# Products of a zeroed tile on TensorE, before the first tokens' turns and in the tail of the first attention

## The chip, the cores and the metric

The kernel runs on one core of one Trainium2 chip. The metric is the device time of one execution in microseconds (us). The engines named below are TensorE (PE in the rows; PEld is its weight load), VectorE (DVE), ScalarE (ACT), GpSimd (POOL) and SyncE (SP), which issues the transfers.

## The reference

Two layers act on x of shape (8, 256, 512): eight batches of 256 tokens. Each layer is an attention over a context of 256 tokens and then a feed-forward, both on the normalised x and both added to it.

```
x = x + L0_xattn(layernorm(x), ctx)   # 16 heads of 32, causal, softmax
x = x + L0_ffn(layernorm(x))          # activations to 8 bits, weights to -1/0/1, silu between
x = x + L1_xattn(layernorm(x), ctx)   # 16 heads, latent context, rotary tables
x = x + L1_ffn(layernorm(x))          # 8 experts, the best 2 of each token
```

The change lies in the first attention, L0_xattn: `qp = q @ Wq.T`, keys and values from `ctx @ Wkv.T`, `attn = softmax(qh kh / sqrt(32))` under a causal mask, and `(attn @ vh) @ Wout.T`.

## The kernel before, in words

x stays on chip for the whole program as 16 tiles of 128 tokens by 512. The layers are four blocks of instructions, one after the other; at the end of a block all engines meet in a barrier. Each engine has its own list of instructions, which it works off strictly in the order written, and semaphores between them.

In the first attention (`layer0_attention`), every float32 operand of a product is split into a high and a low part, and one product becomes three on TensorE (`products`, L44 to L46: high by low, low by high, high by high). ScalarE writes the high part, VectorE the low part (L744 for the turned tokens, L752 for queries and keys, L869 for wq, L786 for the values' product).

TensorE's order is a list of steps, made by `steps_of_layer0` out of tables. A batch has four slots, one for each group of four heads. The kinds of step are

- `S`: the scores of a slot (L374), with the mask added (L377, L378), into the PSUM tile `s`;
- `lnt`: turn (transpose) 128 normalised tokens (`turn_y`, L388);
- `proj`: queries and keys of a slot, 15 products of 256 columns (`project`);
- `v`: values; `T`: turn the probabilities (`turn_probs`, L425 and L420), in three pieces TY, TZ and TX;
- `pv`: the product of probabilities and values (`weigh_values`, L436 and L441);
- `out`: the output projection (`project_out`), 12 products of 512 columns each;
- `xt`: turn the first quantised tokens for the feed-forward; `mean`: a sum over the weights.

The program begins with `BEGIN0` (lnt0, lnt1, proj0, proj1), then the first batch (`FIRST0`), then `STEPS0` for the others, and ends with `END0`, which finishes the last two slots and the output of the last batch.

Every piece but the scores gets one of four PSUM banks, in turn, by its number in the list (`bank_of`). Before it writes, `take_bank` waits until the piece four places earlier, which held the bank, has been read.

At the start, VectorE waits for the first x tiles, takes their statistics, GpSimd makes the inverse deviations, VectorE writes the normalised first 256 tokens (L865) and signals `y0_ready`, for which TensorE's first turn waits. ScalarE and VectorE meanwhile split wq, of which the first `proj` needs all.

Of the kernel before, what the change touches and what calls it, by code (L numbers as in the profile page):

```python
# [13 lines left out]
BF16 = mybir.dt.bfloat16  # L14
# [5 lines left out]
P = 128  # L20
B, S, D = 8, 256, 512
# [137 lines left out]
def pool_deviations(pool, mv, rstd, var, sq, power, tiles, scale=1.0):  # L159
# [21 lines left out]
          ["S1", "proj0", "proj1", "T0"],  # L181
          ["S2", "v0", "pv0", "proj2", "T1"],
          ["S3", "lnt0+", "lnt1+", "v1", "pv1", "proj3", "T2"]]
END0 = ["pv2'", "T3'", "pv3'", "xt0", "out0'", "out1'"]
MEANS0 = {(2, 1): ["S1", "pv3'", "proj1", "out0'", "mean0", "T0"], (5, 2): ["S2", "v0", "out1'", "pv0", "mean1", "proj2", "T1"]}
BANKS0 = 4

# [1 line left out]
def steps_of_layer0():  # L189

    for x in BEGIN0:
        yield x.rstrip("0123"), 0, int(x[-1])
    for b in range(B + 1):
        slots = [END0] if b == B else FIRST0 if b == 0 else STEPS0
        for n, slot in enumerate(slots):
            for x in MEANS0.get((b, n), slot):
                kind, i = x.rstrip("'~+0123"), int(x.strip("'~+")[-1])
                own = b + (1 if kind in ("proj", "v") or "~" in x else 0) + (2 if "+" in x else 0) - (1 if "'" in x else 0)
                if kind == "xt":
                    own = 0  # L200
                if not 0 <= own < B:
                    continue
                if kind == "mean":
                    own = 0
                for part in (("TY", "TZ", "TX") if kind == "T" else (kind,)):
                    yield part, own, i


def layer0_attention(nc, io, X, mv, rstd, ident, identb, store, w1, w2, w_mean, early):
    SCALE = float(HD0) ** -0.5  # L210
    with Memory(nc, "a") as m:
# [30 lines left out]
            return flat[:, at:at + width]  # L242

        y = store.place("y0", 26, [P, TPB, D])
        early_xq, early_xqT, early_s1 = early
        early_yr = store.place("early_yr", 27, [P, D])
        early_amax, early_unit, early_scale = (m.sb(n, [P, TPB]) for n in ("early_amax", "early_unit", "early_scale"))
# [16 lines left out]
        s = m.ps("s", [P, 4, D])  # L264
# [17 lines left out]
        with m.block() as block:  # L282
# [55 lines left out]
            def _(pe):  # L338
                def take_bank(piece):

                    if piece in held_by:
                        kind, b, i = held_by[piece]
                        slot = b * 4 + i
                        if kind == "lnt":
                            pe.wait_ge(y_lo, b * TPB + i + 1)
                        elif kind == "proj":
                            pe.wait_ge(proj_lo, slot + 1)
                        elif kind == "v":
                            pe.wait_ge(v_moved, b * TPB + i + 1)
                        elif kind == "pv":  # L350
                            pe.wait_ge(c_lo, slot + 1)
                        elif kind == "out":
                            pe.wait_ge(added, b * TPB + i + 1)
                        elif kind == "mean":
                            pe.wait_ge(limit_ready, i + 1)
                        elif kind == "TX":
                            pe.wait_ge(k1_copied, slot + 1)
                        else:
                            pe.wait_ge(k0_copied, 2 * slot + (1 if kind == "TY" else 2))
                    return work[bank_of[piece]]  # L360
# [93 lines left out]
                def add_sums(i, out):  # L454
                    pe.wait_ge(ones_ready, 1)
                    pe.wait_ge(w_summed, i + 1)
                    pe.matmul(out[:, 0:1], ones[:, :], total[:, i:i + 1], start=True, stop=True).then_inc(crossed, 1)

                def turn_early_tokens(out):
# [3 lines left out]
                                            identb[:, :])  # L463
                    last.then_inc(early_turned, 1)

                for kind, b, i in steps:
                    if kind == "S":
                        scores(b, i)
                        continue
                    out = take_bank((kind, b, i))  # L470
                    if kind == "lnt":
                        turn_y(b, i, out)
                    elif kind == "proj":
                        project(b, i, out)
                    elif kind == "v":
                        values(b, i, out)
                    elif kind == "pv":
                        weigh_values(b, i, out)
                    elif kind == "out":
                        project_out(b, i, out)  # L480
                    elif kind == "mean":
                        add_sums(i, out)
                    elif kind == "xt":
                        turn_early_tokens(out)
                    else:
                        turn_probs(kind, b, i, out)
# [245 lines left out]
            def _(dve):  # L732
# [115 lines left out]
                def first_statistics(i):  # L848
                    dve.wait_ge(x_in[i], DMA)
                    for tile in range(*loads[i]):  # L850
                        dve.bn_stats(first_stats[:, tile, :], X[:, tile, :])

                def measure(b):
# [3 lines left out]
                        dve.bn_aggr(mv[:, tile, :], first_stats[:, tile, :])  # L857
                    dve.drain().then_inc(measured, 1)

                first_statistics(0)  # L860
                first_statistics(1)
                measure(0)
# [1180 lines left out]
```

## Time and profile before

| | us |
|---|---|
| median of 3 runs | 1048.42 |
| lowest, highest | 1047.9, 1051.86 |
| the profiled execution | 1051.89 |
| its span, first to last instruction | 1050.0 |
| busy in it: TensorE | 983.9 |
| VectorE | 756.1 |
| ScalarE | 646.6 |
| GpSimd | 330.4 |

The profile is one execution. Its times count from the first instruction of the span. A timeline row says when a group of like instructions started, how long it took from the start of its first to the end of its last, and in brackets how long the engine had rested before it and what ended the rest. Ends of products overlap the start of the next ones, so the cost of one in a stream is read from start to start. The granted clock is a share of the full 2.4 GHz of TensorE; 0.50 is 1.2 GHz. The first attention takes from 0 to about 288.7 us, the first feed-forward begins at 289.0.

### The profile page before, as it was taken

What the parts mean: (1) busy time and instruction counts of PE and PEld (TensorE: products, weight loads), DVE (VectorE), ACT (ScalarE), POOL (GpSimd) and SP (SyncE); (2) the same over time, 40 slices, a digit from 0 to 9 for tenths busy, and PEclk for the clock granted to TensorE, in tenths of its full rate; (3) what the DMA queues carried; (4) which work ended last, traced back from release to release, by engine and by line L of the source; (5) the groups of instructions that cost most, each with busy time, mean ns of one, the idle gap of its engine ahead of it and who ended that gap; (6) DMA issues with size and microseconds to landing.
All of it is one profiled execution on the core that took longest, in us unless ns stands there. A gap on an engine that the chain in (4) does not pass through costs nothing. (4 is left out here: it accounts for less than half of the span.)

```text
span 1050.0 us, 20159 instructions
## 1 busy us (share of the span) xinstructions
PE 983.9 (94%) x7516; PEld 774.3 (74%) x7516; DVE 756.1 (72%) x1645; ACT 646.6 (62%) x1701; POOL 330.4 (31%) x385
## 2 busy tenths in 40 slices
PE   5889999998789999789999999999999999999886
PEld 5678888886545554457888888888888888888775
DVE  5768988876678997266667767667776767777566
ACT  4578888786477887455455545545554554555475
POOL 5766777464544330520020020200102010001671
PEclk9899999998999999989999999999999999999999
DMA  8130121000093000620000000000000000000013
GB/s 280 57 121 2 47 87 42 1 2 2 1 267 114 1 1 1 221 61 1 1 22 1 1 22 1 21 1 1 21 1 22 1 2 1 2 1 1 2 41 121
DMA packets 20129, 41.82 MB, mean 40 GB/s; under 512 B 1216, under 2 KB 4544, under 8 KB 19520
## 3 DMA queue, kind: packets, MB, share of 16 engines
q1 hardware_dynamic: 20032, 40.53, 11.6%
q8 instruction: 61, 1.00, 0.4%
q14 instruction: 36, 0.29, 0.1%
HBM read 36.33 MB, written 4.19 MB: 39 GB/s over the span
## 5 line engine op out<-in xcount | busy, mean ns | idle before, releaser
L1565 ACT ACTIVATE c_h<-c_bank_b 128x512 fp32r<-128x512 f32 x64 | 38.3, 598 | 158.8 <-PE c_bank_b L1477 158.8
L668 POOL TENSOR_TENSOR a_probs<-a_probs,a_inv 128x256 f32<-128x256 f32 (+1 forms) x128 | 110.0, 887 | 69.5 <-DVE a_inv L772 69.2
L1579 ACT ACTIVATE probs<-c_score,c_neg_max 128x256 f32<-128x256 f32 x256 | 119.2, 480 | 9.8 <-DVE c_neg_max L1659 9.7
L528 ACT ACTIVATE a_probs<-a_s,a_neg_max 128x128 f32<-128x128 f32 (+1 forms) x256 | 104.4, 436 | 27.5 <-DVE a_neg_max L760 27.3
L1649 DVE TENSOR_TENSOR c_l<-c_bank_b,c_h 128x512 fp32r<-128x512 f32 x64 | 44.3, 692 | 104.3 <-ACT c_h L1565 104.3
L44 PE MATMUL c_acc<-VO_h,c_l 128*128 128x512 f32 x256 | 101.7, 397 | 1.4 <-DVE c_l L1649 1.4
L46 PE MATMUL c_acc<-VO_h,c_h 128*128 128x512 f32 x256 | 100.6, 393 | 0.0
L1570 ACT ACTIVATE c_pT_h<-c_turn 128x512 fp32r<-128x512 f32 x128 | 69.7, 597 | 50.3 <-PE c_turn L1467 50.3
L45 PE MATMUL c_acc<-VO_l,c_h 128*128 128x512 f32 x256 | 100.0, 391 | 0.0
L1298 POOL TENSOR_TENSOR c_ctx_raw<-c_ctx_raw,c_table 128x1024 f32<-128x1024 f32 x8 | 19.0, 2380 | 231.8 <-PE c_bank_b L1477 215.0
L1654 DVE TENSOR_TENSOR c_pT_l<-c_turn,c_pT_h 128x512 fp32r<-128x512 f32 x128 | 81.7, 679 | 1.4 <-ACT c_pT_h L1570 1.4
L1659 DVE TENSOR_REDUCE c_neg_max<-c_score 128x2 f32<-128x512 f32 x128 | 81.7, 680 | 0.8
L1667 DVE TENSOR_SCALAR probs<-probs,c_inv 128x256 f32<-128x256 f32 x256 | 75.6, 358 | 5.0
L44 PE MATMUL c_bank_a<-c_yT_h,A_l 128*128 128x256 f32 x256 | 77.1, 301 | 0.0
L161 POOL TENSOR_SCALAR c_var<-g_mean_var 128x2 f32<-128x2 f32 x7 | 1.6, 226 | 228.3 <-DVEq L1680 228.3
L46 PE MATMUL c_bank_a<-c_yT_h,A_h 128*128 128x256 f32 x256 | 72.4, 283 | 0.0
L45 PE MATMUL c_bank_a<-c_yT_l,A_h 128*128 128x256 f32 x256 | 71.9, 281 | 0.0
L1467 PE MATMUL c_turn<-g_ident,probs 128*128 128x128 f32 x512 | 69.5, 279 | 0.0
L760 DVE TENSOR_REDUCE a_neg_max<-a_s 128x2 f32<-128x256 f32 (+1 forms) x128 | 63.4, 547 | 5.5 <-PE a_s L378 5.2
L1645 DVE TENSOR_TENSOR c_qk_l<-c_bank_a,c_qk_h 128x512 fp32r<-128x512 f32 x64 | 43.9, 687 | 23.8 <-ACT c_qk_h L1561 23.8
L1467 PEld LDWEIGHTS c_turn<-g_ident,probs 128*128 128x128 f32 x512 | 55.1, 141 | 7.8 <-DVE probs L1667 0.3
L1067 PE MATMUL b_down<-w,b_hqT 128*128 128x512 bf16 x256 | 57.9, 379 | 1.5 <-ACT b_hqT L1084 1.5
(281 smaller groups left out, 2939.7 us busy)
## 6 DMA issues: line engine op xcount, KB each, us to landing
w_raw<-in_w SPq DMA_DIRECT2D x8, 1024.0 KB, 5.5
wq<-in_wq SPq DMA_DIRECT2D x1, 4096.0 KB, 22.9
c_ctx_raw<-in_ctx SPq DMA_DIRECT2D x8, 512.0 KB, 3.5
wo<-in_wo SPq DMA_DIRECT2D x1, 4096.0 KB, 13.7
out<-g_x SPq DMA_DIRECT2D x16, 256.0 KB, 2.1
g_x<-in_x SPq DMA_DIRECT2D x7, 512.0 KB, 7.3
wq_raw<-in_wq SPq DMA_DIRECT2D x4, 256.0 KB, 5.0
a_ctx_raw<-in_ctxT SPq DMA_DIRECT2D x8, 128.0 KB, 2.8
```

The costliest lines, as they stand in the source:

```text
L44: pe.matmul(out, ll, rh, start=start and n == 0, stop=False)
L45: pe.matmul(out, lh, rl, start=False, stop=False)
L46: last = pe.matmul(out, lh, rh, start=False, stop=stop and n == len(pairs) - 1)
L528: last = act.activation(probs[i % 2][:, 2 * pair + j, at], s[:, 2 * pair + j, at], ACT.Exp, bias=neg_max[:, pair, q, j:j + 1], accum_out=s ...
L668: last = pool.tensor_tensor(p, p, inv[:, pair, q, :].unsqueeze(2).broadcast_to([P, 2, (q + 1) * P]), ALU.mult)
L760: last = dve.tensor_reduce(neg_max[:, pair, q, :], s[:, 2 * pair:2 * pair + 2, q * P:(2 * q + 1) * P], AX.X, ALU.max, negate=True)
L1467: last = pe.transpose(turn[k][:, hq * P:(hq + 1) * P], probs[p % 2][:, hq, k * P:(k + 1) * P], ident[:, :])
L1570: act.activation(pT_h[:, k, :], turn[k][:, :], ACT.Copy).then_inc(turn_hi, 1)
L1579: last = act.activation(probs[p % 2][:, i, :], score[h][:, t, :], ACT.Exp, bias=neg_max[:, i:i + 1], accum_out=sums[:, i:i + 1])
L1654: dve.tensor_tensor(pT_l[:, k, :], turn[k][:, :], f32(pT_h[:, k, :]), ALU.subtract).then_inc(turn_lo, 1)
L1659: dve.tensor_reduce(neg_max[:, 2 * h:2 * h + 2], score[h][:, :, :], AX.X, ALU.max, negate=True).then_inc(maxed, 1)
L1667: last = dve.tensor_scalar(probs[p % 2][:, i, :], probs[p % 2][:, i, :], inv[:, i:i + 1], None, ALU.mult)
```

## The change

A tile `blank` of 128x512 in bf16 is set to zero by VectorE as its first instruction. `fill(out, n)` multiplies it n times by its own first 128 columns. TensorE waits for the zeros and then does 24 such products before its first step, into the first quarter of the score tile `s`. A new step `fill0` stands first in `END0` and does 12 of them into the bank that the rotation gives it. Nothing reads what they write; each starts afresh (start and stop set).

```diff
--- before.py
+++ after.py
@@ -181,7 +181,7 @@
           ["S1", "proj0", "proj1", "T0"],
           ["S2", "v0", "pv0", "proj2", "T1"],
           ["S3", "lnt0+", "lnt1+", "v1", "pv1", "proj3", "T2"]]
-END0 = ["pv2'", "T3'", "pv3'", "xt0", "out0'", "out1'"]
+END0 = ["fill0", "pv2'", "T3'", "pv3'", "xt0", "out0'", "out1'"]
 MEANS0 = {(2, 1): ["S1", "pv3'", "proj1", "out0'", "mean0", "T0"], (5, 2): ["S2", "v0", "out1'", "pv0", "mean1", "proj2", "T1"]}
 BANKS0 = 4
 
@@ -196,7 +196,7 @@
             for x in MEANS0.get((b, n), slot):
                 kind, i = x.rstrip("'~+0123"), int(x.strip("'~+")[-1])
                 own = b + (1 if kind in ("proj", "v") or "~" in x else 0) + (2 if "+" in x else 0) - (1 if "'" in x else 0)
-                if kind == "xt":
+                if kind in ("xt", "fill"):
                     own = 0
                 if not 0 <= own < B:
                     continue
@@ -242,6 +242,8 @@
             return flat[:, at:at + width]
 
         y = store.place("y0", 26, [P, TPB, D])
+        blank, blanked = m.sb("blank", [P, D], BF16), m.sem("blanked")
+        FILL = (24, 12)
         early_xq, early_xqT, early_s1 = early
         early_yr = store.place("early_yr", 27, [P, D])
         early_amax, early_unit, early_scale = (m.sb(n, [P, TPB]) for n in ("early_amax", "early_unit", "early_scale"))
@@ -353,6 +355,8 @@
                             pe.wait_ge(added, b * TPB + i + 1)
                         elif kind == "mean":
                             pe.wait_ge(limit_ready, i + 1)
+                        elif kind == "fill":
+                            pass
                         elif kind == "TX":
                             pe.wait_ge(k1_copied, slot + 1)
                         else:
@@ -463,6 +467,13 @@
                                             identb[:, :])
                     last.then_inc(early_turned, 1)
 
+                def fill(out, n):
+
+                    for _ in range(n):
+                        pe.matmul(out[:, :], blank[:, 0:P], blank[:, :], start=True, stop=True)
+
+                pe.wait_ge(blanked, 1)
+                fill(s[:, 0, :], FILL[0])
                 for kind, b, i in steps:
                     if kind == "S":
                         scores(b, i)
@@ -480,6 +491,8 @@
                         project_out(b, i, out)
                     elif kind == "mean":
                         add_sums(i, out)
+                    elif kind == "fill":
+                        fill(out, FILL[1])
                     elif kind == "xt":
                         turn_early_tokens(out)
                     else:
@@ -857,6 +870,7 @@
                         dve.bn_aggr(mv[:, tile, :], first_stats[:, tile, :])
                     dve.drain().then_inc(measured, 1)
 
+                dve.memset(blank[:, :], 0.0).then_inc(blanked, 1)
                 first_statistics(0)
                 first_statistics(1)
                 measure(0)
```

At the start of the program, TensorE's list was this (work is the PSUM bank, y the normalised tokens):

```order
L388 MATMUL a_work0<-g_ident,y0_74 128x128 [waits a_y0_ready,a_ident_in]
L388 MATMUL a_work0<-g_ident,y0_74 128x128 x3
L388 MATMUL a_work1<-g_ident,y0_74 128x128 [waits a_y0_ready,a_ident_in]
L388 MATMUL a_work1<-g_ident,y0_74 128x128 x3
L44 MATMUL a_work2<-a_yT_h0,wq0_l_62 128x256 [waits a_wq_lo,a_y_lo]
L45 MATMUL a_work2<-a_yT_l0,wq0_h_61 128x256
```

and is now this, the line numbers being those of the changed kernel:

```order
L473 MATMUL a_s<-a_blank 128x512 [waits a_blanked]
L473 MATMUL a_s<-a_blank 128x512 x23
L392 MATMUL a_work0<-g_ident,y0_74 128x128 [waits a_y0_ready,a_ident_in]
L392 MATMUL a_work0<-g_ident,y0_74 128x128 x3
L392 MATMUL a_work1<-g_ident,y0_74 128x128 [waits a_y0_ready,a_ident_in]
L392 MATMUL a_work1<-g_ident,y0_74 128x128 x3
L44 MATMUL a_work2<-a_yT_h0,wq0_l_62 128x256 [waits a_wq_lo,a_y_lo]
```

The 24 products stand before the turns and wait for the zeros alone; the turns keep their wait.

In the tail of the last batch, from the last turns of slot 2 (probs0) on, TensorE's list was

```order
L420 MATMUL a_work2<-g_ident,a_probs0 128x128 [waits a_normed,a_k1_copied]
L420 MATMUL a_work2<-g_ident,a_probs0 128x128 x3
L436 MATMUL a_work3<-a_pT,V0_1_79 32x256 [waits a_k0_copied,a_c_lo]
L436 MATMUL a_work3<-a_pT,V0_1_79 32x256 x3
L441 MATMUL a_work3<-a_pT,V0_1_79 32x128 [waits a_k1_copied]
L441 MATMUL a_work3<-a_pT,V0_1_79 32x128 x3
L425 MATMUL a_work0<-g_ident,a_probs1 128x128 [waits a_normed,a_k0_copied]
L425 MATMUL a_work0<-g_ident,a_probs1 128x128 x3
L425 MATMUL a_work1<-g_ident,a_probs1 128x128 [waits a_normed,a_k0_copied]
L425 MATMUL a_work1<-g_ident,a_probs1 128x128 x3
L420 MATMUL a_work2<-g_ident,a_probs1 128x128 [waits a_normed,a_k1_copied]
L420 MATMUL a_work2<-g_ident,a_probs1 128x128 x3
```

and is now

```order
L424 MATMUL a_work2<-g_ident,a_probs0 128x128 [waits a_normed,a_k1_copied]
L424 MATMUL a_work2<-g_ident,a_probs0 128x128 x3
L473 MATMUL a_work3<-a_blank 128x512 [waits a_c_lo]
L473 MATMUL a_work3<-a_blank 128x512 x11
L440 MATMUL a_work0<-a_pT,V0_1_79 32x256 [waits a_k0_copied]
L440 MATMUL a_work0<-a_pT,V0_1_79 32x256 x3
L445 MATMUL a_work0<-a_pT,V0_1_79 32x128 [waits a_k1_copied]
L445 MATMUL a_work0<-a_pT,V0_1_79 32x128 x3
L429 MATMUL a_work1<-g_ident,a_probs1 128x128 [waits a_normed,a_k0_copied]
L429 MATMUL a_work1<-g_ident,a_probs1 128x128 x3
L429 MATMUL a_work2<-g_ident,a_probs1 128x128 [waits a_normed,a_k1_copied]
L429 MATMUL a_work2<-g_ident,a_probs1 128x128 x3
```

The 12 products stand between the turns of slot 2 and its product with the values, in bank 3 with the wait (c_lo) that the values' product had. The pieces behind them have moved on by one bank, and with it the waits for the bank: the turns of slot 3 (probs1) begin in bank 1 and end in bank 3, where only the fill was before.

## Rows read from the trace of the kernel before

**Rows 1.** The page: TensorE's busy time and share, and its granted clock in 40 slices.
```profile
PE 983.9 (94%) x7516; PEld 774.3 (74%) x7516; DVE 756.1 (72%) x1645; ACT 646.6 (62%) x1701; POOL 330.4 (31%) x385
...
PEclk9899999998999999989999999999999999999999
```

**Rows 2.** Timeline of TensorE, 8 to 18 us: start, length, engine, line, [rest before].
```profile
8.91 1.94 PE L388 MATMUL a_work<-g_ident,y 128*128 128x128 f32 x8 [8.91 <-DVE y L865]
...
12.42 0.58 PE L44 MATMUL a_work<-a_yT_h,wq_l 128*128 128x256 f32 x1 [1.57 <-DVE a_yT_l L744]
...
15.79 0.41 PE L44 MATMUL a_work<-a_yT_h,wq_l 128*128 128x256 f32 x1
...
16.37 0.28 PE L44 MATMUL a_work<-a_yT_h,wq_l 128*128 128x256 f32 x1
...
17.63 0.28 PE L46 MATMUL a_work<-a_cT_h,wkv_h 128*128 128x256 f32 x1
...
17.84 0.33 PE L374 MATMUL a_s<-a_qk_h,a_qk_l 32*128 32x128 f32 x4
```

**Rows 3.** Busy time in one stretch: busy (count), granted clock, DMA share, GB/s.
```profile
12.40:16.20 3.80, 3.78 (x17) 1.00 1.00 353
```

**Rows 4.** Timeline of VectorE, 7 to 22 us.
```profile
7.76 1.00 DVE L865 TENSOR_SCALAR y<-g_x,g_mean_var,g_rstd 128x512 f32<-128x512 f32 x2 [2.70 <-POOLq L172]
...
8.68 2.49 DVE L869 TENSOR_TENSOR wq_l<-wq_raw,wq_h 128x512 fp32r<-128x512 f32 x4
...
11.09 1.28 DVE L744 TENSOR_TENSOR a_yT_l<-a_work,a_yT_h 128x512 fp32r<-128x512 f32 x2
...
19.59 1.94 DVE L760 TENSOR_REDUCE a_neg_max<-a_s 128x2 f32<-128x256 f32 x4
```

**Rows 5.** Timeline of TensorE: 16 products of 512 columns at the full level.
```profile
289.00 3.61 PE L1058 MATMUL b_up<-w,early_xqT 128*128 128x512 bf16 x16 [1.05 <-PEq L282]
```

**Rows 6.** Timelines of TensorE: rests before the work named.
```profile
35.73 0.33 PE L374 MATMUL a_s<-a_qk_h,a_qk_l 32*128 32x128 f32 x4 [1.72 <-ACT a_probs L528]
...
45.17 0.66 PE L420 MATMUL a_work<-g_ident,a_probs 128*128 128x128 f32 x4 [1.96 <-DVE a_c_l L786]
...
294.31 1.04 PE L1058 MATMUL b_up<-w,b_xqT 128*128 128x512 bf16 x4 [1.47 <-ACT b_xqT L1099]
...
1041.02 0.50 PE L44 MATMUL d_up<-d_wu_h,d_g_l 128*128 128x512 f32 x1 [2.56 <-DVE d_g_l L1946]
```

**Rows 7.** Timeline of TensorE, 270 to 283 us.
```profile
270.05 1.09 PE L425 MATMUL a_work<-g_ident,a_probs 128*128 128x128 f32 x8
...
276.17 1.08 PE L436 MATMUL a_work<-a_pT,V 128*32 128x256 f32 x8 [4.60 <-ACT a_pT L539]
...
277.00 0.69 PE L441 MATMUL a_work<-a_pT,V 128*32 128x128 f32 x8
...
277.61 1.80 PE L425 MATMUL a_work<-g_ident,a_probs 128*128 128x128 f32 x8
...
280.19 0.64 PE L436 MATMUL a_work<-a_pT,V 128*32 128x256 f32 x8 [0.34 <-ACT a_pT L539]
...
280.63 0.42 PE L441 MATMUL a_work<-a_pT,V 128*32 128x128 f32 x8
...
282.11 0.47 PE L44 MATMUL a_work<-wo_h,a_c_l 128*128 128x512 f32 x1 [0.72 <-DVE a_c_l L786]
```

**Rows 8.** Busy time and granted clock of TensorE in two more stretches.
```profile
276.00:277.00 1.00, 0.83 (x9) 0.50 0.00 0
...
1002.00:1006.00 4.00, 4.00 (x32) 1.00 0.00 0
```

**Rows 9.** Timeline of VectorE, 272 to 281 us.
```profile
272.56 0.43 DVE L786 TENSOR_TENSOR a_c_l<-a_work,a_c_h 128x256 fp32r<-128x256 f32 x1 [0.22 <-ACT a_c_h L547]
...
279.89 0.69 DVE L779 COPY a_pT<-a_work 128x512 f32<-128x512 f32 x1 [1.12 <-PE a_work L420]
```

**Rows 10.** Timeline of GpSimd, 274 to 278 us.
```profile
274.47 3.18 POOL L668 TENSOR_TENSOR a_probs<-a_probs,a_inv 128x256 f32<-128x256 f32 x4
```

## The prediction

> **What bounds the kernel now.** I read the page first. TensorE is busy 94% of a span of 1050.0 us, and the row of its granted clock is nearly all nines [rows 1]. So the kernel is bound by TensorE over long stretches, and a change that adds products there can pay only where the engine rests anyway. Then I read the timelines around the two places of the change.
>
> At the start TensorE does nothing until 8.91 us, turns the first tokens (8 transposes, 1.94 us), rests 1.57 us, and begins the first projections at 12.42 [rows 2]. Look at the spacing: the 15 products of 256 columns of projection 0 take from 12.42 to 15.79, 0.225 us each, and from 16.37 to 17.63 there are 11, 0.115 each. That is one level of the clock and then twice that, 1.2 and then 2.4 GHz. The column of the granted clock says 1.00 for 12.4 to 16.2 all the same [rows 3]; it plainly has no record before the first rise, and the spacing has to be read there instead.
>
> In the tail of the first attention TensorE rests 4.60 us, until 276.17, and works on at 0.50 of the clock [rows 7, 8]. The products of values and the turns that follow are twice as long as the same work a little later or earlier: 1.08 us against 0.64 for L436, 1.80 against 1.09 for L425.
>
> **The first part: 24 products at the start.** They add nothing that the program waits for if they end before the first tokens are ready, since TensorE has no other work. VectorE's memset of 128x512 in bf16 stands before its first statistics, whose data it otherwise waits for until about 3.4 us, and I cost it at nothing; if that cover went, it would be some 0.2 us. The products start at about 1.0 us, an estimate from the first engine rows near 0.7. One product of 512 columns costs 0.215 us at the full level (16 in 3.61 us from 289.00, less the tail of the last) [rows 5], and so 0.43 at the half level. So the 24 take 5.2 us if all ran full and 10.3 if none did. They start low. In the projections the clock rose 3.8 us after dense work began. With the same delay, 9 products run low and 15 at full: 1.0 + 3.8 + 3.2 = 8.0 us, before the 8.91 of the turns. A rise 3 us later ends them at 9.5. Even that is hidden, since the turns then take about half as long and the next engine in the chain is late anyway: VectorE works without a gap from 7.76 through the low halves of wq until 11.17, and only then takes up the low halves of the turned tokens, which end at 12.37 [rows 4]. The projections at 12.42 wait for those and not for TensorE. So their start does not move, whatever the turns gain.
>
> What can be gained is the level of the clock from 12.42 on. If it were full there, the 30 products of projections 0 and 1 would end at 12.42 + 30 x 0.1145 = 15.85 in place of about 17.75, and the scores would start 1.9 us earlier than 17.84. VectorE's statistics between the two low halves take some of that back, and I put the first maxima at 17.9 in place of 19.59 [rows 4], a gain of 1.7.
>
> But between the faster turns (8.91 to about 9.95) and 12.42 TensorE would rest 2.5 us. What do rests of that kind do in this trace? I went through every rest of TensorE above 1.9 us that began at the full level. There are nine, the first ending at 45.17 and the last at 1041.02 [rows 6]. (At 35.73 it fell after one of only 1.72 us, with another of 0.72 shortly before.) After six of them the clock was at half soon after work had begun again (45.17, 59.02, 248.65, 276.17, 444.74 and 1008.46; 0.50 in 276 to 277 us, for example), and after three it stayed at 1.00 (426.89, 1000.93 and 1041.02: 1.00 in 1002 to 1006) [rows 6, 8]. Where it fell, it fell between 0.3 us before and 1.8 us after the work resumed, and came back only after some microseconds of work (low from before 276.17, full again at 280.19, for example [rows 7]). A fall within that time of 12.42 gives the projections some 0.1 to 1.8 us of full clock first, which is 0 to 0.9 us gained, and a rise a little later than the 16.2 of now, which takes up to 0.8 us back. I take a gain of 0.3, with ends of -0.2 and 1.7 for this part.
>
> The Trainium skill (TensorE: Matmul & The Clock Gate, Part 4, PE-mode transpose) says that transposes do not count as activity for the clock in the way of products. By that rule the turns would not break the rest, which would be from 8.0 to 12.42, and the fall would be near certain; without it, two in three. The eight turns from 8.91 were followed by products at the half level, which agrees but does not separate the two.
>
> **The second part: 12 products in the tail.** The list of steps gives the fill a PSUM bank as it gives one to every piece. It takes the bank of the values' product before, and so waits until VectorE has written that low half, at 272.56 + 0.43 = 272.99 [rows 9]. The pieces behind it move one bank on. They then wait for copies of the piece one earlier or later, all of which their own operands wait for already, so this costs nothing. The 12 products run from 273.05 to 273.05 + 12 x 0.215 = 275.65, before the copy that L436 waits for is made, at 276.17 [rows 7]. The rest of 4.60 us becomes one of about 1.5 (271.57 to 273.05) and one of 0.5. That is shorter than any of the nine above; one of 1.47, ending at 294.31, left the clock at 1.00 [rows 6]; the fall after 1.72 warns that it is not far off. I expect the full level to hold.
>
> Then the chain goes: L436 and L441, 0.44 + 0.36 in place of 0.83 + 0.61 (starts of 276.17, 277.00 and 277.61 against 280.19, 280.63 and the turns after) [rows 7]. The turns of the last probabilities start at 276.97, but their second half waits for GpSimd, which ends at 277.65 (274.47 + 3.18) [rows 10]. That is what becomes late next. Second half 277.70 to 278.17, last turns until 278.77 instead of 279.85, where VectorE copies them [rows 9]: 1.08 us gained. The copy is the last wait of L441 at 280.63, and the output projection at 282.11 follows it through one high and one low half that do not change [rows 7]. 24 products of that projection, the addition and the barrier run as before. So this part gives 1.1 us; its ends are 0 (the clock falls all the same) and 1.7 (TensorE's own saving of 0.39 + 0.25 + 0.7 there, and some in the last values' product and after, if the clock would otherwise have stayed low longer).
>
> **The sum.** 0.3 + 1.1 = 1.4 us off. The profiled execution took 1051.89 us for its span of 1050.0, and the median of the three runs is 1048.42, 3.5 below it; the work inside doesn't tell which low stretches the other runs had. 1051.89 - 1.4 = 1050.5 for that execution, and the same difference against the median gives 1047.0.
>
> The Trainium skill (same page, Part 1) says that the point at which the clock rises differs from run to run of one kernel. By that rule the 0.3 of the first part is one draw from its ends. The one trace here cannot show it; three times that lie 4.0 us apart agree.
>
> **The rivals.**
> - The clock holds at the start too, as after three of nine rests. For it: those three. Against it: the rest of 2.5 us stands behind transposes only. 1.7 + 1.1 = 2.8 off: 1045.6.
> - Nothing arrives. The clock falls at both places in spite of the products, or the earlier work meets the fixed times behind it (GpSimd's normalised tokens of the second batch, the weights' sums). For it: 1.96 us was enough for a fall, and once 1.72 [rows 6], and 0.5 + 1.5 is near. 1048.4.
> - Slower: products of zeros leave the clock at the half level. Then the 24 take 24 x 0.43 = 10.3 us, to 11.3, and stand in front of the turns at 8.91. These move by 2.4 us; VectorE's work up to 11.17 no longer covers them, and the projections start at about 14.7. In the tail the products run on the full level that they find, and cost nothing. 1048.4 + 2.3 = 1050.7. It decides as soon as the 24 end after about 9.7. Against it: nothing in the trace, where no zero tile is multiplied.
> - The shift moves the low stretches in between (47, 60 and 248 us) to other places or away. Each costs about half its length where TensorE is what is waited for: 1.5 us or so for one like that around 277, and more for the one after 248.65, which is the longest. Against it: a shift of under 2 us is small. It can have either sign: 1043.5 or 1051, two stretches less or more and the forecast's gain.
>
> **How the numbers follow.** Chances: forecast 0.42, clock held at the start too 0.24, nothing arrives 0.13, slower 0.10, stretches moved 0.11 (0.06 of it faster). The range takes in the first two with the spread of a median of three, and reaches to the slower case: 1043.4 to 1050.6. A measurement of this kernel can tell about 0.5%, 5.2 us, from no change. Faster by that (below 1043.2) needs the second case and two vanished stretches: 0.06. Slower by that (above 1053.7) needs the zeros case and more: 0.03. Within it 0.91.
>
> **What the profile after would show.** The 24 products end before 8.9 us and their spacing halves on the way (else the slower rival). The products at 12.4 us are 0.115 apart for a microsecond or so and then 0.21 (forecast), or 0.115 all through (first rival). At 276 us the clock reads 1.00, L436 x8 is 0.64 long, the last turns wait for GpSimd, and the output projection starts 1.1 us earlier against the scores before it. A start of the first projections later than 12.5, or 0.50 at 276, would prove a part wrong.

## The result and the profile after

The changed kernel took 1049.11 us (median of 22 runs, 1043.86 to 1051.63). The kernel before, run beside it, took 1050.74 (22 runs, 1046.71 to 1055.66). The ratio is 0.9972, with a 95% interval of 0.9959 to 0.9985: faster by 0.28%, or 2.9 us (1.6 to 4.3), and within the 0.5% that I called no change. The two medians themselves lie 1.6 us apart. A second measurement gave 0.9972 again (0.9954 to 0.9991). The first three runs of the kernel before, 1048.42, were a low draw.

The page of the changed kernel, TensorE's row and its granted clock, reads almost as before [rows 1]; the 36 products are in the busy time:

```profile
PE 988.6 (94%) x7535; PEld 773.9 (74%) x7552; DVE 756.0 (72%) x1646; ACT 645.8 (62%) x1701; POOL 330.6 (32%) x385
...
PEclk9899999998999999989999999999999999999998
```

The start, on TensorE's timeline (start, length, engine, line, and in brackets the rest before):

```profile
1.17 8.20 PE L473 MATMUL a_s<-a_blank 128*128 128x512 bf16 x24 [1.17 <-DVE a_blank L873]
...
9.21 1.04 PE L392 MATMUL a_work<-g_ident,y 128*128 128x128 f32 x8
...
12.34 0.38 PE L44 MATMUL a_work<-a_yT_h,wq_l 128*128 128x256 f32 x1 [2.09 <-DVE a_yT_l L757]
...
13.60 0.28 PE L45 MATMUL a_work<-a_yT_l,wq_h 128*128 128x256 f32 x1
...
14.05 0.41 PE L45 MATMUL a_work<-a_cT_l,wkv_h 128*128 128x256 f32 x1
...
14.26 0.41 PE L46 MATMUL a_work<-a_cT_h,wkv_h 128*128 128x256 f32 x1
...
17.24 0.28 PE L45 MATMUL a_work<-a_cT_l,wkv_h 128*128 128x256 f32 x1
...
17.57 0.33 PE L378 MATMUL a_s<-a_qk_h,a_qk_l 32*128 32x128 f32 x4
```

Against [rows 2]: the 24 products took 8.20 us and ended at 9.4, late by 0.4 for the turns, which waited for nothing else. The turns took 1.04 us in place of 1.94. The first projections began at 12.34, within 0.1 us of where they began before. They ran 0.115 us apart until 13.8, then 0.21 us apart until 17.2. So the clock rose under products of zeros, held over the turns, and fell in the projections. The scores came 0.27 us earlier. The granted clock now has its record (columns: stretch, length, busy and count, granted clock, DMA share, GB/s), which [rows 3] lacked:

```profile
6.00:7.00 1.00, 1.00 (x4) 1.00 0.88 293
...
8.00:9.00 1.00, 1.00 (x7) 1.00 0.89 283
...
12.00:13.00 1.00, 0.66 (x5) 1.00 0.81 232
...
14.00:15.00 1.00, 1.00 (x7) 0.50 1.02 303
...
17.00:18.00 1.00, 1.00 (x21) 0.89 1.02 387
```

The first two rows count the products of zeros: 4 in a microsecond, and 7 in one two microseconds later. The column of the clock reads 1.00 for both, so it has no record yet there.

VectorE, to be held against [rows 4], is what the projections wait for, and it is unchanged up to there:

```profile
8.59 2.50 DVE L883 TENSOR_TENSOR wq_l<-wq_raw,wq_h 128x512 fp32r<-128x512 f32 x4
...
11.00 1.29 DVE L757 TENSOR_TENSOR a_yT_l<-a_work,a_yT_h 128x512 fp32r<-128x512 f32 x2
...
19.11 1.95 DVE L773 TENSOR_REDUCE a_neg_max<-a_s 128x2 f32<-128x256 f32 x4
```

The tail, TensorE again, against [rows 7]:

```profile
271.24 2.54 PE L473 MATMUL a_work<-a_blank 128*128 128x512 bf16 x11 [1.69 <-DVE a_c_l L799]
...
274.14 0.64 PE L440 MATMUL a_work<-a_pT,V 128*32 128x256 f32 x8 [0.36 <-ACT a_pT L552]
...
274.57 0.43 PE L445 MATMUL a_work<-a_pT,V 128*32 128x128 f32 x8
...
274.93 0.65 PE L429 MATMUL a_work<-g_ident,a_probs 128*128 128x128 f32 x4
...
275.76 0.63 PE L429 MATMUL a_work<-g_ident,a_probs 128*128 128x128 f32 x4 [0.18 <-POOL a_probs L681]
...
277.17 0.64 PE L440 MATMUL a_work<-a_pT,V 128*32 128x256 f32 x8 [0.34 <-ACT a_pT L552]
...
279.09 0.47 PE L44 MATMUL a_work<-wo_h,a_c_l 128*128 128x512 f32 x1 [0.72 <-DVE a_c_l L799]
...
286.19 2.10 PE L1072 MATMUL b_up<-w,early_xqT 128*128 128x512 bf16 x9 [1.27 <-PEq L284]
```

11 of the 12 products have a record. The values' product is 0.64 long where it was 1.08, the second half of the turns starts at 275.76 and names GpSimd as what it waited for, and from the last maxima to the first product of the feed-forward it is 17.81 us (268.38 to 286.19) where it was 18.60 (270.40 to 289.00). Counted from the same maxima, the output projection starts 1.0 us earlier (279.09 and 282.11). Both engines that the prediction named stand where it put them, against [rows 9, 10]:

```profile
270.54 0.42 DVE L799 TENSOR_TENSOR a_c_l<-a_work,a_c_h 128x256 fp32r<-128x256 f32 x1 [0.22 <-ACT a_c_h L560]
...
276.86 0.69 DVE L792 COPY a_pT<-a_work 128x512 f32<-128x512 f32 x1
...
272.44 3.18 POOL L681 TENSOR_TENSOR a_probs<-a_probs,a_inv 128x256 f32<-128x256 f32 x4
```

The two profiled executions differ by 3.8 us (spans of 1050.0 and 1046.2). That is not all the change. Following the start of each of the 32 scores through both traces splits it: 0.27 at the first scores, 0.62 at the scores of slot 1 of the last batch after losses and gains on the way, 1.40 more in the next step, where the half level lasted from 248.4 to 258.6 before and from 249.3 to 256.1 now, 0.79 in the tail (1.0, counted from VectorE's low half at 272.56 and 270.54 to its first work in the next block), and 1.0 behind the attention, where nothing was changed. The largest of the losses and gains on the way lie between 35 and 65 us: 1.05 lost by the scores of slot 0 of batch 1, with the half level from 44.5 to 51.3 in place of two shorter stretches, and 1.36 gained in the step after it, where the clock had fallen at 60.7 before and did not fall now. The 1.0 behind the attention arises in the last 70 us; up to 982 us the two traces keep their distance from the first product of the feed-forward within 0.3. At the end the half level lies elsewhere, as one row of the kernel before and one of the changed kernel show:

```profile
1010.00:1013.00 3.00, 3.00 (x16) 0.50 0.45 165
```

```profile
1038.00:1046.00 8.00, 4.06 (x10) 0.50 0.35 131
```

### The profile page after: what moved, and what is told of

Its sections match the earlier page's. It is cut to its first block and busy times, and to the rows that moved or that the text cites. A ratio compares the mean times of both kernels' runs of the same rounds, so it can differ in the third digit from the quotient of the medians.

```text
span 1046.2 us, 20214 instructions
## 1 busy us (share of the span) xinstructions
PE 988.6 (94%) x7535; PEld 773.9 (74%) x7552; DVE 756.0 (72%) x1646; ACT 645.8 (62%) x1701; POOL 330.6 (32%) x385
```

## The experiments

Each ratio is taken against runs of the kernel before made beside the kernel in question; the kernels measured together have these runs in common. A profile is one execution, and a kernel has one profile where nothing else is said.

### The two parts apart

```diff
# e1_start
-END0 = ["fill0", "pv2'", "T3'", "pv3'", "xt0", "out0'", "out1'"]
+END0 = ["pv2'", "T3'", "pv3'", "xt0", "out0'", "out1'"]
# e2_tail
-                fill(s[:, 0, :], FILL[0])
```

> The 24 products at the start alone, the 12 in the tail left out. Theory A (each part gains by the clock in the work right behind it): the first scores start 0.3 to 1.9 us before the 17.84 of the kernel before, by how early the clock falls after 12.4 us; the tail is as in the kernel before, the clock at 0.50 at the values' product after a rest of about 4.6 us. Time 0.3 to 1.9 us below before, ratio 0.998 to 1.000. Theory B (most of the measured 2.9 us comes from low stretches that moved elsewhere in the attention): the start as in A, but the output projection of the last batch already 2 us or more earlier than before, and the ratio near 0.998.

> The 12 products in the tail alone; TensorE still waits for the zeros at the start. Theory A: projections from 12.4 us at the half level as before, first scores at about 17.8; tail: clock 1.00, turns of the last probabilities wait for GpSimd, from the start of the last maxima to the first product of the next block 1.0 us less than before. Time 1.0 us below before, ratio 0.999. Theory B: nothing to be told from before, as the place of the low stretches up to 250 us is that of before.

Start alone: 1050.48 us, ratio 1.0004 (0.9985 to 1.0024), no difference to be told. Its first scores started at 17.36. Tail alone: 1046.51 us, ratio 0.9961 (0.9938 to 0.9984), first scores at 18.08. So what is measurable is the tail's. Its size was beyond both expectations. The traces give two reasons. One is that the profile of the tail-only kernel shows none of the half level at 47 and 60 us that the kernel before had; by 65 us it was 1.2 us ahead, in work that the 12 products do not touch. The other is the tail of the start-only kernel; compare with [rows 7]:

```profile
271.92 1.08 PE L440 MATMUL a_work<-a_pT,V 128*32 128x256 f32 x8 [4.59 <-ACT a_pT L552]
...
273.36 1.97 PE L429 MATMUL a_work<-g_ident,a_probs 128*128 128x128 f32 x8
...
275.12 1.06 PE L424 MATMUL a_work<-g_ident,a_probs 128*128 128x128 f32 x4
...
276.11 1.08 PE L440 MATMUL a_work<-a_pT,V 128*32 128x256 f32 x8
```

Here the half level outlasted the turns and the last values' product too (1.06 and 1.08 long, 0.60 and 0.64 in the profiled execution of the kernel before), and the stretch from the last maxima to the feed-forward took 19.39 us.

The start of the same kernel differs from the changed kernel's. Its clock fell at 11.9, in the rest before the projections, and these ran at the half level until 15.3:

```profile
12.41 0.58 PE L44 MATMUL a_work<-a_yT_h,wq_l 128*128 128x256 f32 x1 [2.44 <-DVE a_yT_l L757]
```

```profile
11.80:12.00 0.20, 0.00 (x0) 0.63 0.73 236
```

### Filling the rest between the turns and the projections

```diff
# e3_bridge
                     if kind == "lnt":
                         turn_y(b, i, out)
+                        if (b, i) == (0, 1):
+                            fill(s[:, 0, :], 9)
```

> The changed kernel with 9 more products of the zeroed tile right behind the turns of the first tokens, which fill the rest of 2.1 us before the first projections. Theory A (the rest between turns and projections makes the clock fall at about 13.8): the clock stays at 1.00 through the projections, the first scores start at about 15.9 us (17.57 in the changed kernel), first maxima at 17.9 or earlier (19.11), and the time is up to 1.3 us below the changed kernel, if later rests do not take it back. Rival (the fall has another cause, the rest does not matter): the clock falls within the projections as before, scores at 17.5.

```profile
8.84 1.07 PE L392 MATMUL a_work<-g_ident,y 128*128 128x128 f32 x8 [0.47 <-DVE y L881]
...
9.74 2.11 PE L473 MATMUL a_s<-a_blank 128*128 128x512 bf16 x9
...
12.35 0.38 PE L44 MATMUL a_work<-a_yT_h,wq_l 128*128 128x256 f32 x1 [0.50 <-DVE a_yT_l L759]
...
14.32 0.36 PE L44 MATMUL a_work<-a_cT_h,wkv_l 128*128 128x256 f32 x1 [0.29 <-DVE wkv_l L890]
...
16.57 0.33 PE L378 MATMUL a_s<-a_qk_h,a_qk_l 32*128 32x128 f32 x4
```

The clock held through all 30 products, and the first scores started at 16.57, 1.0 us before the changed kernel's. The two further profiles with these 9 products show the same, and all three with 24 at the start and without them a fall. So the rest of 2.1 us was what made the clock fall. They did not come at 15.9, for at 14.32 TensorE waited for VectorE's low half of wkv. What held VectorE up is the work before it, of which GpSimd's part of the same low half is shown first:

```profile
12.01 1.29 POOL L716 TENSOR_TENSOR wkv_l<-wkv_raw,wkv_h 128x512 fp32r<-128x512 f32 x1 [0.52 <-ACT wkv_h L598]
...
12.22 1.36 DVE L752 TENSOR_TENSOR a_cT_l<-a_ctx_raw,a_cT_h 128x256 fp32r<-128x256 f32 x1
```

VectorE's 1.36 us here were 0.42 in the changed kernel (start at 12.20), where GpSimd started its part after it, at 12.35. In the five profiles with products at the start in which GpSimd started first, this work took 1.35 to 1.44 us and ended 0.3 us after GpSimd's; in the nine others it took 0.41 or 0.42. The earlier turns let ScalarE, and so GpSimd, start earlier, and with that the two meet. Of the 1.27 us ahead of the kernel before at the first scores, 0.85 were left at the second and 0.73 at 248 us. Time: 1046.07 us, ratio 0.9965 (0.9947 to 0.9983), not to be told from the changed kernel's.

### A longer start

```diff
# e5_start36
-        FILL = (24, 12)
+        FILL = (36, 12)
```

> 36 products at the start in place of 24. Theory A: 12 more at the full level, 2.6 us, so they end at about 11 to 12 us and the turns of the first tokens, ready at 8.8, wait for them by 2 to 2.7 us; ScalarE and VectorE behind them are late by that less the slack of 0.6 or so, and the first projections start at about 14.3 in place of 12.35. With no rest between, the clock is at 1.00 in them. The first scores then start at about 18. Rival (the products are hidden even so, since VectorE is what is waited for): projections at 12.4.

TensorE, and then VectorE:

```profile
1.17 9.62 PE L473 MATMUL a_s<-a_blank 128*128 128x512 bf16 x36 [1.17 <-DVE a_blank L873]
...
10.63 1.04 PE L392 MATMUL a_work<-g_ident,y 128*128 128x128 f32 x8
...
13.24 0.38 PE L44 MATMUL a_work<-a_yT_h,wq_l 128*128 128x256 f32 x1 [1.57 <-DVE a_yT_l L757]
...
16.85 0.33 PE L378 MATMUL a_s<-a_qk_h,a_qk_l 32*128 32x128 f32 x4
```

```profile
8.78 2.49 DVE L883 TENSOR_TENSOR wq_l<-wq_raw,wq_h 128x512 fp32r<-128x512 f32 x4
...
11.89 1.29 DVE L757 TENSOR_TENSOR a_yT_l<-a_work,a_yT_h 128x512 fp32r<-128x512 f32 x2 [0.63 <-ACT a_yT_h L522]
```

The turns started 1.6 us after their tokens were ready, where 2 to 2.7 were expected, but the projections only 0.9 later than in the changed kernel. ScalarE took up the turned tokens at 11.26 and did both in one go, where in the kernel before it took the first at 10.04 and the second at 10.89, and VectorE rested just 0.63 us. My 14.3 counted the delay in full and left out that the turns at the full level and ScalarE's gaps give half of it back. With no rest long enough for a fall, the projections ran at the full level, and the scores started at 16.85, earlier than with 24. So a start that covers the wait for the turns and overshoots brought earlier scores than one that ends in time, in this profile and in the one of e11_36_tail_246 below (16.83). VectorE's work before wkv took 0.41 us here, as GpSimd started after it. This kernel was timed in a single execution, 1042.97 us.

### The rest before the scores of slot 1 of the last batch

```diff
# e4_bridge_246 (with e3's bridge); e8_tail_246 (with no products at the start);
# e10_246_alone (with neither part of the change)
+MEANS0[7, 1] = ["fill1", "S1", "pv3'", "proj1", "out0'", "T0"]
-                        fill(out, FILL[1])
+                        fill(out, FILL[1] if i == 0 else 9)
```

> As the kernel with the 9 products behind the first turns, and 9 more in front of the scores of slot 1 of the last batch, where TensorE rests 2.6 us (before 248.65 in the kernel before) and the clock then was at half for 6 to 10 us. Theory A: it stays at 1.00 there, the 12 products of the output projection behind it cost 2.8 us in place of up to 5.1, and the last block of the attention ends about 2 to 3 us earlier than with the bridge at the start alone; ratio to before about 0.994. Rival (TensorE is not what is waited for there): clock 1.00, but the next scores start no earlier, since VectorE and ScalarE set them.

> The 12 products in the tail and 9 before the scores of slot 1 of the last batch; none at the start. Theory A (the start brings 0.3 us, the tail 1 to 2, the rest before those scores up to 4 in the runs where the clock falls there): from the scores of slot 1 to those of slot 2 7.6 us, and a ratio of 0.995, the two groups of times gone. Rival (the start matters as much as the other two): 1 us or more above the kernel that has the products at the start and its bridge as well.

> Neither part of the change: only 9 products before the scores of slot 1 of the last batch. Theory A (the two groups of times, some 5 us apart, are the clock falling or not behind that rest): the upper group, above 1049.5, is gone, the median is near the lower group of the kernel before, 1047, ratio 0.996; the tail has its low clock, 18.6 to 19.4 us from the last maxima to the next block. Rival (the groups come from the whole of the attention): two groups still, 5 us apart.

In the kernel before, the scores of slot 1 and of slot 2 started at 248.65 and 260.25, 11.60 us apart. This step turned out to have two lengths and something in between. The rest ahead of it and the clock in it, of the kernel before (profiled with the half level), the clock of the same kernel in another execution, and both rows of e4_bridge_246, where the 9 products fill the rest:

```profile
248.65 0.48 PE L374 MATMUL a_s<-a_qk_h,a_qk_l 32*128 32x128 f32 x4 [2.58 <-ACT a_probs L528]
...
250.00:254.00 4.00, 2.95 (x33) 0.50 0.00 0
```

```profile
250.00:254.00 4.00, 2.94 (x32) 1.00 0.01 2
```

```profile
246.77 0.33 PE L379 MATMUL a_s<-a_qk_h,a_qk_l 32*128 32x128 f32 x4
...
250.00:254.00 4.00, 3.88 (x22) 1.00 0.01 2
```

| from scores of slot 1 to slot 2 | us |
|---|---|
| kernel before, three profiles | 11.60, 7.62, 7.62 |
| changed kernel, two profiles | 10.20, 7.62 |
| start alone, tail alone, bridge, start of 36 | 7.62, 10.19, 7.62, 7.63 |
| the five kernels with the 9 products there | 7.62, 7.62, 7.62, 7.63, 7.62 |

Where the clock falls, the step costs up to 4.0 us more; it fell in three of nine profiles without the products and in none of five with them. Five profiles are few for "never". The times point the same way. With the bridge: 1043.11 us, ratio 0.9941 (0.9918 to 0.9963). With the tail only: 1043.61, ratio 0.9928 (0.9904 to 0.9953). Alone: 1048.03, ratio 0.9969 (0.9950 to 0.9987). Only the last shows the 9 products' share by itself, 0.1 to 0.5%; what they add to the bridge (0.9965) or to the tail (0.9961) is less than the intervals can tell. The rival of the second, that the start matters as much, is not borne out, for nothing lost shows without it, but the intervals leave room for the 1 us that it asked for. The third shows that my picture of the two groups was too simple: three of its twelve runs were still above 1050 us (twelve of nineteen of the kernel before, run beside it), so the upper group thinned and did not vanish. Its first scores, at 19.30, are the latest of all: its x tiles landed 0.4 us later than in the profile before, and its projections ran at the half level to the last but one, until 18.9.

### More rests, and the longest combination

```diff
# e7_all_rests (with e4's): 2 products before S2 of batch 0, 11 before the turn of batch 3
+MEANS0[1, 0] = ["S0", "fill2", "lnt0+", "pv2'", "T3'", "proj0"]
+MEANS0[0, 2] = ["fill3", "S2", "v0", "pv0", "proj2", "T1"]
-                        fill(out, FILL[1])
+                        fill(out, (FILL[1], 9, 11, 2)[i])
# e11_36_tail_246 (with the 9 of e4, no bridge)
+        FILL = (36, 12)
```

> The kernel with the bridge and the 9 products before the last batch's slot 1, and in the first batches 2 more products before the scores of slot 2 and 11 before the turn of batch 3, where TensorE rests 2.7 us and the clock fell at 60.6 in the kernel before. Theory A: the clock at 1.00 from 60 to 64 us, 0.5 to 1.5 us more than without them in the executions where it fell there; 2 products before slot 2 may not be enough to hold the clock near 36 us. Ratio about 0.993, the kernel with the bridge and the 9 is at 0.994. Rival: in the first 60 us GpSimd and VectorE set the pace, and nothing more comes.

> 36 products at the start, 12 in the tail and 9 before slot 1 of the last batch. Theory A: scores from 16.9 us, 7.6 us between the scores of slots 1 and 2, 17.6 us from the last maxima to the next block: about 1043, ratio 0.993, 1 us or less below the kernel without products at the start. Rival (the longer start costs what it brings, in executions where the clock rises late): at or above 1044.

The next row shows the 11 products in the rest of 2.70 us that ended at 59.02 before. The clock held behind them, and the scores, 1.05 us ahead of the kernel before at the first, were 1.84 ahead at slot 1 of batch 1. The 2 before slot 2 did not hold the clock: it fell at about 36 us as before.

```profile
55.65 2.55 PE L475 MATMUL a_work<-a_blank 128*128 128x512 bf16 x11
...
58.42 0.63 PE L394 MATMUL a_work<-g_ident,y 128*128 128x128 f32 x4 [0.22 <-POOL y L676]
...
60.00:64.00 4.00, 3.82 (x48) 1.00 0.02 5
```

That the 11 products did this is likely, but one profile does not show it. The same stretch of e4_bridge_246, which rests there for 2.71 us as before, also reads 1.00, and its scores of slot 1 of batch 1 were 1.98 ahead:

```profile
60.00:64.00 4.00, 3.83 (x50) 1.00 0.00 0
```

Of the 13 profiles without these products the clock stayed up there in four (e4_bridge_246, the changed kernel's first, the tail alone, the 9 products alone), and the step of that batch from slot 0 to slot 1 was 9.0 to 9.1 us long in place of 10.4. Each of the four had had only one stretch of half level since 20 us, though; the nine that had had two, at about 36 and 46 us, all fell at 60. The kernel with the 11 had these two and did not fall, which speaks for the products.

It took 1044.86 us, ratio 0.9937 (0.9915 to 0.9959). The kernel with 36: 1046.26 us, ratio 0.9931 (0.9908 to 0.9954). By its ratio this kernel came out as its theory said (0.993). By its median it came out on the rival's side (1044 or more). Three of its eight runs took 1041.2 to 1043.4 us and five 1046.2 to 1046.6, so two groups of times were left here too, with the step of slot 1 short in the profile, which is one of the upper group. The intervals of all four kernels with tail and slot 1 overlap. Each is 0.6 to 0.7% below the kernel before, by its point value at least twice what the changed kernel gained (0.28%).

### The changed kernel and the kernel before again

> The changed kernel again, beside the three below and on their chip. Theory A: start and tail as in its first profile where the draw is the same: 24 products ended by about 9 us, clock 1.00 in the tail, 17.8 us from the last maxima to the first product of the feed-forward. Its times fall in two groups some 4 us apart, by whether the clock falls behind the rest before the scores of slot 1 of the last batch. Ratio to before 0.997. Rival: the groups are something else, and that stretch takes the same 10.2 us in every profile of it.

> The kernel before once more, for another draw of where the clock falls. Theory A: from the last maxima to the next block 18.6 to 19.4 us, 0.8 to 1.8 more than with the products in the tail; between the scores of slots 1 and 2 of the last batch 7.6 us if its time is near 1047, 10 to 11.6 if it is near 1052. Rival: the time does not go with that stretch.

> As the look before this one, a third draw of the kernel before: both stretches again, with the same two theories.

The changed kernel again: 1048.45 us, ratio 0.9972 (0.9954 to 0.9991), and in its profile the step of slot 1 took 7.62 us, not 10.20, which refutes the rival. The two further executions of the kernel before took 1047.32 and 1048.78 us, both with 7.62 us in that step. Now there are enough draws of each stretch to size the two terms, in us:

| | without the products | with them |
|---|---|---|
| first scores start | 17.84, 17.85, 17.96, 18.08, 17.51, 19.30 | 17.57, 17.36, 17.69 (24); 16.57, 16.67, 16.79 (24 and bridge); 16.85, 16.83 (36) |
| last maxima to first product of the feed-forward | 18.60, 18.89, 18.76, 19.39, 19.48 | 17.81, 17.59, 17.61, 17.62, 17.60, 17.61, 17.62, 17.59, 17.83 |
| behind the attention, to the end | 761.0, 759.5, 761.3, 758.8, 761.0 | 760.0, 757.7, 761.3, 760.3, 758.1, 756.4, 758.6, 757.8, 760.9 |

(The first row is sorted by the products at the start, the other two by those in the tail.)

## Why the prediction was right, and where its sizes were off

**The start, 0.3 us.** The size held, and its mechanism in one profile of three. The means in the table are 18.09 without and 17.54 with 24 products, 0.55; without the one draw of 19.30 it is 0.3, and since one of the six without products started its scores at 17.51, a difference of this size is not clear of the draws. The projections did not move and the turns gained nothing, as said. The clock fell 1.5 us into the projections in the changed kernel's first profile, rose again at 17.2, later than the 16.2 of the kernel before, and gave 0.27 us, which is the predicted chain. In the two other profiles it fell 0.6 us before the projections, outside the 0.3 that the prediction read from its rows (the row of 276.17 itself has the fall 0.45 us ahead of the work). No product there ran at the full level first, and what they gained came from an earlier rise, at 15.3 and 15.6, where I had expected a later one. That 0.3 came out in the mean is therefore in part luck. The bridge shows that the rest was what made the clock fall. The end of 24 products at 8.0 was too early by 0.4 to 1.4 us: the clock rose later in some executions, as the Trainium skill says (TensorE: Matmul & The Clock Gate, Part 1: the point of the rise differs between runs of one kernel), and the traces here agree, with 24 products in 7.20 to 8.20 us, and the projections without them at the half level until 15.5 in one profile and 18.9 in another.

**The rule on transposes that the prediction cites.** The rows now say more than they did. With products in front, the eight turns ran at the full level in all eight profiles (1.04 to 1.07 us in place of 1.94). Behind them the clock fell in all three profiles in which a rest of 2.1 to 2.4 us followed, and in none of the three with 9 products there nor of the two with a start of 36, where the rest was 1.57 us. This shows the rest at work and leaves open what the turns alone count for.

**The tail, 1.1 us.** The mechanism was right in each link: clock at 1.00, GpSimd late next, the copy on VectorE, the output projection. In the two profiles compared above the projection came 1.0 us earlier, 1.1 by the forecast, of which 0.8 was left at the first product of the feed-forward. The size is 1.4 us in the mean of all profiles (19.02 against 17.65), 0.8 to 1.9 by draw, and the two sets do not overlap. What was too small is the term's single draw: I priced the half level as it lay in the one profile, up to the turns, and named a longer one as an end of the range, and it was seen in two of five.

**The sum, 1.4 us.** By the traces 0.3 to 0.55, and 1.4: 1.7 to 2.0, which lies inside the 1.6 to 4.3 measured, near its lower edge; the forecast's 1.4 lies just below it. The range held the time (1043.4 to 1050.6 against 1049.11) and the sign is right. The point, 1047.0, was 2.1 us too low, and that is an error of the base and not of the change: it was counted from a median of three, 2.3 us below that of 22 runs. Where the other 1 us or so of the gain comes from is not settled. Three stretches could hold it. One is the step of slot 1, with three long draws of nine, whose chance the change may shift. One is the step of batch 1 at 60 us, 1.2 to 1.4 us shorter where the clock does not fall. One is the 760 us behind the attention, 760.3 in the mean without the tail's products and 759.0 with them, with draws 2.5 and 4.9 us apart inside the sets. This last time goes with one more place: eight of the fourteen profiles have the half level near 477 us and took 759.5 to 761.3, the six others 756.4 to 758.8. It was there in four of the five profiles without the tail's products and in four of the nine with them. The traces are too few for any of the three.

**The rivals.** Clock held at the start: refuted for 24 products, in all three profiles without the bridge; true with a bridge or 36. Its price was too high. The scores gained 1.0 to 1.3 us where I had 1.9, with the bridge because of the wait for wkv (0.45 us), with 36 because the projections were late by 0.9. Of this 0.6 to 0.85 lasted to the second scores, where I had 1.7 at the first maxima; where that part went was not followed. Nothing arrives: refuted for the tail, by the ratio of the tail alone; for the start alone the time shows no gain. Products of zeros leave the clock low: refuted by the first trace, since their spacing halves and the products of 12.34 us run at 0.115. Stretches that move: this is what spreads the times. The rest before 248.65 was a right place, and it has cost up to 4.0 us, more than the 1.5 or so that I gave a stretch in general; the rest before 59.02 is another. (With 1.5 each, the rival's own times would be 1044.0 and 1050.0, not the 1043.5 and 1051 that I wrote.)

## What to carry to other kernels

Look for rests of the engine with the gated clock, and price not the rest but the work behind it at half speed: here 2.6 us of rest could cost 4.0 us more in the next step, and with 9 products that nobody reads it did not in any of five profiles. Fill up to the moment at which the waiting work starts, or past it a little; a fill that ends early and leaves 2 us of rest before the dense work brought 0.3 to 0.55 us where one without the rest brought 1.2 to 1.5 (mean of 18.09 against 16.57 to 16.85), of which 0.9 to 1.1 were left at the second scores. Ask too what the earlier work will meet: here it brought GpSimd's part of a split ahead of VectorE's, and VectorE lost 0.9 us by it. Where one kernel's times spread over 4 us by such draws, one profile gives the mechanism but not the size; take several before sizing a term.

## What the runs showed of the hardware

- Products of a tile of zeros raise and hold TensorE's clock as others do: 24 of 512 columns took 7.20 to 8.20 us in place of 10.3 at the half level throughout.
- The record of the granted clock can lack its beginning: it read 1.00 for 12.4 to 16.2 us at a spacing of 0.21 us for 256 columns in the kernel before.
- An operation of VectorE's that takes 0.41 or 0.42 us (L752 of e3_bridge) took 1.35 to 1.44 us in the five profiles in which an operation of GpSimd's on other tiles had started 0.1 to 0.2 us before it, and ended 0.3 us after that one.
- The same rest of 2.6 us was followed by a fall of the clock in three of nine executions, and the half level then lasted 6.8 us twice and 10.2 us once. Between such draws the rest of the attention is rigid: from 73 to 242 us the starts of the scores of any two profiles kept their distance within 0.3 us.
